# Cross-attention set-up done between the items: pair weights made one by one, keys transposed once with the affine step in the eviction, batch-by-batch first items

**Trace summary.** One profiled execution on the slowest core, in us unless ns is written; L12 is line 12 of the kernel. 1 busy time (PEld: TensorE's weight loads), 2 busy tenths in 40 slices (PEclk: granted clock), 3 DMA queues, 4 the chain that ended last, 5 costly groups with the idle time before them and its releaser, 6 DMA issues.

```text
span 614.0 us, 13787 instructions
## 1 busy us (share of the span) xinstructions
PE 569.4 (93%) x4917; PEld 455.9 (74%) x4917; DVE 515.4 (84%) x1191; ACT 362.9 (59%) x728; POOL 60.1 (10%) x88
## 2 busy tenths in 40 slices
PE   4567999999999999999999999999998979999994
PEld 3455888888888888888888888888855758577773
DVE  2976888888888888888888888886597877999998
ACT  1436676666766667666676666765465464356542
POOL 1682000000000000000000000000053020000002
PEclk8669999999999999999999999999989998999998
DMA  8434000000000000000000000000000010112001
GB/s 221 140 105 167 2 2 1 1 2 0 0 0 0 0 0 0 0 0 0 0 0 0 0 1 1 1 1 2 2 1 1 1 62 9 35 36 69 0 2 35
DMA packets 15539, 13.83 MB, mean 23 GB/s; under 512 B 928, under 2 KB 12048, under 8 KB 15504
## 3 DMA queue, kind: packets, MB, share of 16 engines
q1 hardware_dynamic: 11248, 11.27, 5.9%
q10 hardware_dynamic: 4256, 2.10, 1.5%
HBM read 12.84 MB, written 0.52 MB: 22 GB/s over the span
## 4 chain that ended last, share of the span: by engine, by line
PE 80%; DVE 14%; ACT 2%; DMA 2%; issue 2%; ACTq 1%; POOL 1%; DVEq 0%
PE ps L1209 20%; PE ps L1134 16%; PE ps L1231 7%; PE ps L1233 7%; PE ps L1232 7%; PE ps L1491 2%; PE ps L1493 2%; PE ps L1492 2%; PE ps L1476 2%; PE ps L1478 2%; PE ps L1477 2%; DMA ctx_sb<-in_ctx 2%; DVE kvf L721 1%; PE ps L1295 1%; PE ps L1246 1%
## 5 line engine op out<-in xcount | busy, mean ns | idle before, releaser
L443 ACT CAST pth<-ps 128x768 f16<-128x768 f32 x128 | 102.3, 799 | 120.6 <-PE ps L1134 120.6
L788 DVE TENSOR_TENSOR ptl<-ps,pth 128x768 f16<-128x768 f32 x128 | 122.5, 957 | 27.1 <-ACT pth L443 26.3
L782 DVE TENSOR_REDUCE neg_max<-ps 128x1 f32<-128x768 f32 x128 | 121.3, 948 | 0.8 <-PE ps L1209 0.2
L450 ACT ACTIVATE probs<-ps,neg_max 128x768 f32<-128x768 f32 x128 | 115.7, 904 | 3.7 <-DVE neg_max L782 2.7
L1134 PE MATMUL ps<-ident,probs 128*128 128x128 f32 x812 | 111.1, 273 | 4.1 <-ACT probs L450 2.7
L1134 PEld LDWEIGHTS ps<-ident,probs 128*128 128x128 f32 x812 | 92.6, 141 | 20.6 <-ACT probs L450 3.9
L1209 PE MATMUL ps<-kv,qkh 128*128 128x512 f16 (+1 forms) x512 | 104.7, 327 | 0.9 <-ACT qkh L425 0.6
L1233 PE MATMUL ps<-pth,kv 128*128 128x256 f16 x384 | 104.7, 273 | 0.0
L1232 PE MATMUL ps<-ptl,kv 128*128 128x256 f16 x384 | 104.7, 273 | 0.0
L1231 PE MATMUL ps<-pth,kv 128*128 128x256 f16 x384 | 104.6, 273 | 0.0
L1209 PE MATMUL ps<-kv,qkl 128*128 128x512 f16 (+1 forms) x256 | 62.9, 327 | 0.0
(11 more groups left out here) (190 smaller groups left out, 989.0 us busy)
## 6 DMA issues: line engine op xcount, KB each, us to landing
w<-in_L_ffn_w_out SPq DMA_DIRECT2D x1, 2048.0 KB, 9.8
w1n<-in_L_ffn_w SPq DMA_DIRECT2D x8, 256.0 KB, 3.4
w2n<-in_L_ffn_w SPq DMA_DIRECT2D x8, 256.0 KB, 3.6
ctx_sb<-in_ctx ACTq DMA_DIRECT2D x4, 256.0 KB, 9.7
w<-in_L_xattn_Wkv SPq DMA_DIRECT2D x1, 768.0 KB, 10.9
x_cur<-in_x ACTq DMA_DIRECT2D x1, 512.0 KB, 4.6
w<-in_L_xattn_Wq SPq DMA_DIRECT2D x1, 384.0 KB, 9.2
w<-in_L_xattn_Wout SPq DMA_DIRECT2D x1, 384.0 KB, 10.5
```

Source lines behind the costliest of these rows:

```text
L443: nc.scalar.copy(pth[:, k % 2, :, j * P:(j + 1) * P], PT_PS[:, 0:NK].rearrange("p (i q) -> p i q", i=KT)).then_inc(probsT_high_ready, 1)
L450: nc.scalar.activation(probs[:, j, :], S_PS[j][:, 0:NK], ACT.Exp, bias=neg_max[:, j:j + 1], accum_out=den[:, 2 * (k % 8) + j, :]).then_inc ...
L782: nc.vector.tensor_reduce(neg_max[:, j:j + 1], S_PS[j][:, 0:NK], op=ALU.max, axis=AX.X, negate=True).then_inc(max_ready, 1)
L788: nc.vector.tensor_tensor(ptl[:, k % 2, :, q], PT_PS[:, 0:NK].rearrange("p (i q) -> p i q", i=KT), pth[:, k % 2, :, q], ALU.subtract).then ...
```

**Timings so far.**

| what | value |
|---|---|
| time, median of 3 runs | 615.3 us (614.93 to 615.59) |
| span of the profiled execution | 614.0 us |
| TensorE matmul busy | 569.4 us (93%) |
| VectorE busy | 515.4 us (84%) |
| ScalarE busy | 362.9 us (59%) |
| GpSimd busy | 60.1 us (10%) |
| chain that ended last, by engine | PE 80%, DVE 14%, ACT 2%, DMA 2% |
| one pass of an item, VectorE: maximum, low part of the probabilities | 948 ns, 957 ns |
| low part of the attended rows, of the queries (VectorE) | 425 ns, 422 ns |
| exponentials; high part of the probabilities (ScalarE) | 904 ns, 799 ns |
| high part of the attended rows, of the queries (ScalarE) | 372 ns, 390 ns |

**Computes.**

```python
def _L0_xattn_ref(x, latents, ln_m_g, ln_m_b, ln_l_g, ln_l_b, Wq, Wkv, Wout):
    heads, dim_head = (16, 64)
    scale = dim_head ** (-0.5)
    x = layer_norm(x, ln_m_g, ln_m_b)
    lat = layer_norm(latents, ln_l_g, ln_l_b)
    q = lat @ Wq
    kv_input = jnp.concatenate([x, lat], axis=1)
    k, v = jnp.split(kv_input @ Wkv, 2, axis=-1)
    q, k, v = (split_heads(q), split_heads(k), split_heads(v))
    attn = jax.nn.softmax(jnp.einsum('bhid,bhjd->bhij', q, k) * scale, axis=-1)
    out = jnp.einsum('bhij,bhjd->bhid', attn, v)
    return out.transpose(0, 2, 1, 3).reshape(b, m, heads * dim_head) @ Wout

x = x + _L0_xattn_ref(ctx_1024, _layernorm(x, axis=-1), ...)
x = x + _L0_ffn_ref(_layernorm(x, axis=-1), ...)            # 8 linear experts, top 2
x = x + _L1_xattn_ref(_layernorm(x, axis=-1), ctx_1024, ...)
x = x + _L1_ffn_ref(_layernorm(x, axis=-1), ...)            # 8 GELU experts, top 2
```

**Patch.** The set-up is spread over the run. Only the first pair's weights are folded before the items; pair p's transposes follow in item 2 (p = 1) or 8(p - 1) + 1, its products in item 6 or 8(p - 1) + 4, in PSUM bank 7, which queries and projection also use. They go into a two-slot buffer directly, and GpSimd's copies are gone. The first eight items run batch by batch (heads 0 and 1 of each batch). ScalarE normalises a key tile in one pass, TensorE transposes it, and ScalarE evicts it with the layer norm's scale and shift as per-partition columns; the high and low parts of the transposed keys come from that. TensorE transposes the result back, and the keys in their first order are split from there. Keys of batches 1 to 3 go through the probabilities' PSUM banks during items 0 to 5. The loads are reordered, the expert weights are loaded after item 7, and the item loop and the expert loop are unrolled on every engine.

```diff
--- before.py
+++ after.py
...
-KEY_PARTS = ((0, SC), (SC, NK))
+PT_SLOTS = 4
+KEY_PARTS = ((SC, NK), (0, SC))
...
-        ab_all = sb("ab_all", [P, HEADS, 4, P], F16)
-        ab = sb("ab", [P, 2, 4, P], F16)
+        mid = sb("mid", [P, E, FF])
+        ab = sb("ab", [P, 2, 2, 4, P], F16)
...
+        ptT = sb("ptT", [P, PT_SLOTS, 2 * KT * SQ], F16)
...
+        WT_PS = bank(7, 0, 3 * P).rearrange("p (a n) -> p a n", a=3)
+        AB_PS = bank(7).rearrange("p (h a n) -> p h a n", h=2, a=2)
+        KEYS_PS = (bank(5, 0, SQ), bank(4))
...
+            return n % 2 if n < PAIR_ITEMS else n // B
...
+            return n // 2 if n < PAIR_ITEMS else n % B
...
+            return 2 if p == 1 else PAIR_ITEMS * (p - 1) + 1
...
+            return 6 if p == 1 else PAIR_ITEMS * (p - 1) + 4
...
+        keys_items, keys_back_items = {2: 2, 4: 3}, {0: 0, 3: 2, 5: 3}
...
+            pair_weights(0, 1, w_first_loaded)
+            load(sp, x_cur[:, QT:NT, :], A["x"].rearrange("b (j p) d -> p (b j) d", p=P)[:, QT:NT, :], x_loaded[1])
+            for b in range(1, B):
+                load(sp, ctx_sb[:, b, :, :], ctx_v[:, b, :, :], ctx_loaded[b])
+            sp.wait_ge(ctx_loaded[1], 16)
+            pair_weights(1, NPAIR, w_rest_loaded)
...
+            sp.wait_ge(probs_ready, 2 * PAIR_ITEMS)
+            small_loads()
...
-                pool.tensor_copy(ab[:, h % 2, :, :].bitcast(U32), ab_all[:, h, :, :].bitcast(U32)).then_inc(head_ab_ready, 1)
...
+            def keys_low(b, k):
+                lo, hi = KEY_PARTS[k]
+                pool.wait_ge(keysT_high_ready, 2 * b + k + 1)
+                pool.tensor_tensor(ktl[:, b, lo:hi], early[:, b * NK + lo:b * NK + hi], kth[:, b, lo:hi],
+                                   ALU.subtract).then_inc(keysT_low_ready, 1)
...
+                nc.scalar.copy(wqkvT[:, p % 2, :, :], WT_PS).then_inc(pair_wT_copied, 1)
...
+                nc.scalar.copy(ab[:, p % 2, :, 0::2, :], AB_PS).then_inc(pair_ab_high_ready, 1)
...
+                nc.scalar.activation(early[:, b * NK + lo:b * NK + hi], KEYS_PS[k], ACT.Identity,
+                                     bias=ln_cols[:, g + 1:g + 2], scale=ln_cols[:, g:g + 1]).then_inc(keysT_copied, 1)
...
+                    nc.scalar.activation(kvf[:, b, i, :], src, ACT.Identity, bias=shift[:, m:m + 1],
+                                         scale=rstd[:, m:m + 1]).then_inc(keys_normalised, 1)
...
+                nc.scalar.copy(kvh[:, b, :, :], keys_tiles(PT_PS[:, 0:NK])).then_inc(kv_high_ready, 1)
...
+            normalise_keys(0, 0, 1)
+            normalise_keys(0, 1, 2)
+            act.wait_ge(ln_loaded, 64)
+            keys_T(0, 0)
+            pair_T(0)
+            keys_T(0, 1)
+            pair_AB(0)
+            for k in range(2):
+                normalise_keys(1, k, 3)
+            queries_high(0)
+            for k in range(2):
+                normalise_keys(2, k, 4)
+            for n in range(ITEMS):
+                if n in keys_items:
+                    keys_T(keys_items[n], 0)
+                    keys_T(keys_items[n], 1)
+                if n and n in keys_back_items:
+                    keys_back_high(keys_back_items[n])
+                if n >= 1:
+                    probs_T_high(n - 1, 1)
+                exponentials(n, 0)
+                if n == 0:
+                    keys_back_high(0)
+                if n >= 2:
+                    attended_high(n - 2)
+                if n + 1 < ITEMS:
+                    queries_high(n + 1)
+                if n in pairs_T:
+                    pair_T(pairs_T[n])
+                if n in pairs_AB:
+                    pair_AB(pairs_AB[n])
+                if n == 0:
+                    keys_T(1, 0)
+                    keys_T(1, 1)
+                if n == 1:
+                    keys_back_high(1)
+                probs_T_high(n, 0)
+                exponentials(n, 1)
+                if n == 2:
+                    for k in range(2):
+                        normalise_keys(B - 1, k, B + 1)
...
-            with act.Fori(1, E // 2 - 1) as i:
-                for s in range(2):
-                    expert(i * 2 + s, s)
-            for s in range(2):
-                expert(E - 2 + s, s, last=s == 1)
+            for e in range(2, E):
+                expert(e, e % 2, last=e == E - 1)
...
+                nc.vector.tensor_copy(kth[:, b, lo:hi], src).then_inc(keysT_high_ready, 1)
...
+                nc.vector.tensor_tensor(ab[:, p % 2, :, 1::2, :], AB_PS, ab[:, p % 2, :, 0::2, :],
+                                        ALU.subtract).then_inc(pair_ab_low_ready, 1)
...
+                nc.vector.tensor_tensor(kvl[:, b, :, :], keys_tiles(PT_PS[:, 0:NK]), kvh[:, b, :, :],
+                                        ALU.subtract).then_inc(kv_low_ready, 1)
...
+            key_stats(0, split=True)
+            key_stats(1)
+            keys_high(0, 0, low=True)
+            keys_high(0, 1, low=True)
+            pair_AB_low(0)
+            key_stats(2)
+            queries_low(0)
+            key_stats(B - 1)
+            for n in range(ITEMS):
+                maximum(n, 0)
+                if n in keys_items:
+                    keys_high(keys_items[n], 0)
+                    keys_high(keys_items[n], 1)
+                if n in keys_back_items:
+                    keys_back_low(keys_back_items[n])
+                if n >= 1:
+                    probs_T_low(n - 1, 1)
+                if n >= 2:
+                    attended_low(n - 2)
+                if n + 1 < ITEMS:
+                    queries_low(n + 1)
+                maximum(n, 1)
+                if n in pairs_AB:
+                    pair_AB_low(pairs_AB[n])
+                if n == 0:
+                    keys_high(1, 0)
+                    keys_high(1, 1)
+                if n == 1:
+                    keys_back_low(1)
+                probs_T_low(n, 0)
+                if n >= 2:
+                    accumulate(n - 2)
...
+            def pair_T(p):
+                pe.wait_ge((w_rest_loaded if p else w_first_loaded), 48)
+                if p:
+                    pe.wait_ge(q_low_ready, pair_T_item(p) + 2)
...
+                transpose(WT_PS[:, 0, :], wq_sb[:, c:c + P])
+                transpose(WT_PS[:, 1, :], wkv_sb[:, c:c + P])
+                transpose(WT_PS[:, 2, :], wkv_sb[:, HEADS * DH + c:HEADS * DH + c + P]).then_inc(pair_wT_made, 1)
...
+            def pair_AB(p, h):
+                if h:
+                    pe.wait_ge(pair_ab_made, 2 * p + 1)
...
+                    pe.wait_ge(pair_wT_copied, p + 1)
+                    if p:
+                        pe.wait_ge(q_low_ready, pair_AB_item(p) + 2)
+                r = slice(DH * h, DH * h + DH)
+                wT = wqkvT[r, p % 2, :, :]
+                mm(AB_PS[:, h, 0, :], wT[:, 0, :], wT[:, 1, :], start=True, stop=True)
+                mm(AB_PS[:, h, 1, :], wT[:, 2, :], wout_sb[r, p, :], start=True, stop=True).then_inc(pair_ab_made, 1)
...
+            def keys_T(b, k):
+                lo, hi = KEY_PARTS[k]
+                pe.wait_ge(keys_normalised, KT * b + (QT, KT)[k])
+                if b == 1:
+                    pe.wait_ge(kv_low_ready, 1)
+                elif b:
+                    pe.wait_ge(probsT_low_ready, 4 * b - 5)
+                for i in range(lo // P, hi // P):
+                    last = transpose(KEYS_PS[k][:, i * P - lo:i * P - lo + P], kvf[:, b, i, :])
+                last.then_inc(keysT_made, 1)
+            def keys_back(b):
+                pe.wait_ge(keysT_copied, 2 * b + 2)
+                if b:
+                    pe.wait_ge(probsT_low_ready, 2 if b == 1 else 4 * b - 3)
+                for i in range(KT):
+                    last = transpose(PT_PS[:, i * P:(i + 1) * P], early[:, b * NK + i * P:b * NK + (i + 1) * P])
+                last.then_inc(kv_made, 1)
...
+                if j == 0 and n < 2:
+                    if n:
+                        pe.wait_ge(kv_low_ready, 2)
+                    else:
+                        pe.wait_ge(keysT_copied, 4)
+                if j and n + 1 in keys_items:
+                    pe.wait_ge(keysT_copied, 2 * keys_items[n + 1] + 2)
+                if j and n + 1 in keys_back_items:
+                    pe.wait_ge(kv_low_ready, keys_back_items[n + 1] + 1)
...
+                pe.wait_ge(q_low_ready, min(n + 4, ITEMS))
+                if n + 2 in pairs_T:
+                    pe.wait_ge(pair_wT_copied, pairs_T[n + 2] + 1)
+                if n + 2 in pairs_AB:
+                    pe.wait_ge(pair_ab_low_ready, pairs_AB[n + 2] + 1)
...
+            keys_T(0, 0)
+            pair_T(0)
+            keys_T(0, 1)
+            pair_AB(0, 0)
+            pair_AB(0, 1)
+            queries(0)
+            for n in range(ITEMS):
+                scores(n, 0)
+                if n in keys_items:
+                    keys_T(keys_items[n], 0)
+                    keys_T(keys_items[n], 1)
+                if n in keys_back_items:
+                    keys_back(keys_back_items[n])
```

(184 more changed lines are left out.)

455 lines of the change are left out of this document (157 added, 298 removed).

**Outcome.** Run time went up by 2.4%.

The changed kernel takes 629.8 us (median of 3 runs, 629.09 to 631.87) against 615.3 us; the ratio is 1.0239 with a 95% interval of 1.0211 to 1.0266. It is 14.5 us slower.

A forecast was written before the change was run, and what follows sets the result against it. TensorE was taken to set the time in the items, but not ahead of them. Terms: -24 early start, +11 first items, +8 pair work, +8 stalls, -1 unrolling and copies, about +2 us; forecast 617 us, between 607 and 625.

The forecast's parts named there:

- the first items: Items 0 to 5: seven more uses of the probabilities' PSUM banks, about 2.7 us each, make TensorE wait; estimated loss 11 us.
- the pairs: Seven pairs' weights moved among the items: 8 us of TensorE work plus 8 us of stall in the sum.
- The gain of the early start: Set-up ahead of the items: first scores start near 18 us instead of 42.49, a gain of some 24 us.
- The stall: Waits for the next queries' low part before the probabilities' transposes: up to 0.9 us at 14 places, 8 to 12 us.
- The work: TensorE's work for seven pairs: about 1.1 us each, products about 0.7 and transposes 0.4, 8 us.
- The strongest way to the other side: At the pairs' work: queries are ready, stalls vanish, time falls to about 609 us; any faster outcome had chance 0.40.
- Unrolling and GpSimd's copies: Unrolled loops and GpSimd's removed copies: worth about 1 us of gain.

**Why the prediction was wrong.**

The prediction was +2 us, 607 to 625; measured were +14.5 us and 629.8 us. Its picture, an early start that is paid back in the items, is the one that the runs show. What failed are the sizes of its two costs, the first items (11 us) and the pairs (16 us), and within the first a term that it put at nothing, the granted clock of TensorE. In the trace the sum is -26.3 + 20.7 + 22.3 - 0.7, or +16.0 us, for an execution that took 2 us longer than the median one. The differences between kernels below are taken by their ratios to the kernel before, timed beside each.

**The cause of the measured outcome.** The change starts the attention items 26.3 us earlier (first scores at 16.19 us instead of 42.49). TensorE, which sets the pace of the items, then has to make the transposed keys of three batches and the weights of seven head pairs, which were set-up before, in its program order among them, through PSUM banks that the items use, and loses 43.0 us on it: 20.7 us from item 1's queries to item 7's and 22.3 us behind them. With all the moved work left out the kernel took 588.9 us, 42.5 us less than the changed kernel and 27.8 us less than the kernel before; with the pairs alone left out 606.0 us. So the moved work costs more at its new place than the early start saves.

**The gain of the early start** was put at 24 us and was 26.3 us. This step was right. A part of it does not come from moving work: the first reciprocal roots for the layer norm end at 5.39 us instead of 10.02, so 4.6 us are gained ahead of the normalising. How much the reordered loads, the shorter normalising and the moved work each give was not tested.

**The first items** were given 11 us and lost 20.7. The prediction priced a trip of keys through the probabilities' banks by the time that the banks are held, 2.7 us, and let part of seven such trips run under other work of the item. The price was about right, the overlap was not: the next instruction in TensorE's order was the transposes of probabilities, which need the same banks, so nearly the whole trip stood on the path. For the keys of batch 2 TensorE finished the transposes back at 47.44 us and issued its next instruction at 50.34. Of these 2.90 us, 1.0 passed until ScalarE, busy normalising the next keys, came to the eviction, and 1.9 were high part, low part and hand-over. Two kernels had a granted clock of 1.00 here: one in which the keys of batches 1 to 3 are not turned back into their first order, and one that does all the work and gives TensorE identity transposes in its waits; from item 1's queries to item 7's the first took 44.32 us and the second 53.03, so the turn of one batch cost 2.9 us (2.4 us by the median times). With nothing moved it took 37.62 us, so 6.7 us more went to the three batches' first transposes of keys, with the waits for their eviction, and to the first moved pair's transposes (1.15 us). That makes 15.4 us at the full clock. The other 5.3 us were not in the prediction at all: in the changed kernel TensorE's granted clock fell behind these waits, to a mean of 0.88 between 20 and 80 us, and the work between them ran partly at 1.2 GHz. With the identity transposes in the waits it stayed at 1.00, and the kernel's median time fell by 3.6 us (1.3 to 5.9). The Trainium skill, TensorE: Matmul & The Clock Gate, section on HAM oscillation, describes that idle gaps throw the engine back to the slow clock. The trace agrees in part: behind the 2.90 us wait the granted clock was 0.79 between 48 and 56 us, and between 40 and 48 us, ahead of it, 1.00; but in the kernel with the pairs' work behind the transposes of probabilities the same wait, 2.74 us until 49.31, was followed by 1.00 between 48 and 56 us.

**The pairs** were given 8 us of work and 8 of stall, 16 in all, and cost 1.15 + 2.24 us each in the trace, 23.7 us for seven, nearly all of it in the 22.3 us behind item 7; with them left out the kernel was 25 us faster than the changed one. The stall was estimated at up to 0.9 us a place, which the trace bears out (0.64 us of wait and about 0.2 of hand-over at each of 14, 11.7 us), but the sum then took the lower end, 8 us, of an estimate of 8 to 12. The work was priced at 1.1 us a pair, 0.7 of it for the products, about their length in the kernel before (0.65 us to the next instruction); they took 1.37 us, and a pair's work 1.72 us, 12 us for seven: one bank now holds both heads' results, and the second head's products wait for the first's. Over seven pairs these 0.72 us are 5 us that the diff showed (the new wait between the two heads) and the sum left out. That it is this wait is read from the two traces; no run takes the wait away alone. The Trainium skill, TensorE: Matmul & The Clock Gate, section on packing small matmuls, says that matmuls in different parts of the array can run at the same time; the two lengths, 0.65 us without the wait and 1.37 us with it, agree with that.

**The strongest way to the other side**, that the queries are ready when the pair's work comes, did not happen: TensorE waited 0.64 us for their low part at each of the 14 places. It can be had in half of the places: with the pairs' work placed behind the transposes of probabilities the kernel took 623.05 us, and the items with a pair's transposes fell from 7.04 to 6.42 us. Those with its products stayed at 7.99 us (8.12 before), since there the projection has to wait until the bank is evicted. Of the 7.8 us that this kernel gained, 4.5 lie in the items from 8 on; the rest lies in the first items, where its clock was 0.97 and not 0.88.

**Unrolling and GpSimd's copies** were put at 1 us. From the last queries to the end the changed kernel's span is 0.7 us shorter relative to the kernel before (16.7 us behind at the last queries, 16.0 us at the end), which is within what runs of one kernel differ by (2.8 us between the three of the changed kernel).

The clock's share rests on single traces. Its mean between 20 and 80 us differed from kernel to kernel (0.88, 0.93, 0.97, 1.00), also where the first items differed in one pair's work alone, so how much of it belongs to the waits and how much to where they happened to fall is open.

**What to carry to other kernels.**

In this kernel, set-up work that was moved into a loop whose engine is busy all the time cost its full length there, and more than that where it went through a buffer that the next instruction of the same engine needs. Price such work as transposes plus both evictions plus hand-overs, with nothing running under it, unless the program order puts independent work behind it. Before giving up a set-up stage of 26 us, add up what the same work takes at its new place, with each new wait in the diff in the sum at its measured length. Where work shares a PSUM bank with the loop, look on both sides of it: moving it away from the wait ahead can put the same wait behind.

**What the runs showed of the hardware that was not expected.**

Eight fp32 matmuls on 64 rows each took 0.65 us to the next instruction when the two row halves followed each other freely into two banks, and 1.37 us when a wait kept the halves apart. In the changed kernel TensorE's granted clock fell behind waits of 1.97, 2.90 and 1.97 us (until 33.44, 50.34 and 68.43 us), to 0.88 in the mean of the first items, and identity transposes put into the waits held it at 1.00. It did not fall behind every such wait: in the kernel with the pairs' work behind the transposes of probabilities it stayed at 1.00 behind waits of 2.74 and 1.97 us (until 49.31 and 65.73 us). While 5.8 MB were loaded beside the items, between 85 and 130 us, a plain item still took 5.89 us, as it did without loads.
